# Regrouping the value products and the turned maxima in the middle steps of a cross-attention and expert kernel

## What was changed

In the middle steps TensorE does the keys ahead of value group 0; value group 1 follows group 0 at once, ahead of scores 2; scores 3 go ahead of units 8 and 9; the router's products go ahead of value group 2; group 3 follows group 2 at once, and the turned maxima come behind it. ScalarE copies the first half of the values and normalises the rows of s - 1 ahead of the rounding of the queries.

```diff
@@ ScalarE, step(s), 0 < s < B
                     exp(s, 1)
                     round_keys(s)
                     exp(s, 2)
+                    values(s, 0)
+                    normalise_x2(s)
                     round_queries(s)
-                    normalise_x2(s)
-                    values(s, 0)
                     exp(s, 3)
                     copy_x2(s)
                     if s == B - 3:
@@ TensorE, step(s), 0 < s < B
                     unit_scores(s, 3, 5)
                     b_scores(s, 1)
                     outputs(s)
+                    keys(s)
                     values(s, 0)
-                    keys(s)
+                    values(s, 1)
                     b_scores(s, 2)
                     unit_scores(s, 5, 7)
                     queries(s)
                     unit_scores(s, 7, 8)
-                    values(s, 1)
+                    b_scores(s, 3)
                     unit_scores(s, 8, 10)
-                    b_scores(s, 3)
                     turn_x2(s)
                     unit_scores(s, 10, 12)
+                    router(s)
                     values(s, 2)
-                    router(s)
+                    values(s, 3)
                     turn_maxima(s)
-                    values(s, 3)
```

## The program it belongs to

```python
def attention(q, k, v):                 # per sequence; k = v = ctx, q = layernorm(x)
    qh, kh, vh = heads(q @ W_q), heads(k @ W_k), heads(v @ W_v + b_v)
    scores = einsum('bihd,bjhd->bhij', qh, kh) / sqrt(16)
    scores = where((j < i) | (i == 0) & (j == 0), scores, -inf)
    probs = softmax(scores)
    return einsum('bhij,bjhd->bihd', probs, vh).reshape(B, S, 256) @ W_o + b_o

x = x + attention(layernorm(x), ctx, ctx)
x = x + experts(layernorm(x))           # softmax router, top 2 of 8, capacity 512, two layers with relu
```

## The kernel as it stood

| of the profiled execution | |
|---|---|
| span | 414.4 us |
| its own time beside it | 414.23 to 418.91 us over the 3 runs, median 414.64 |
| PE busy | 363.7 us, 88% |
| DVE busy | 293.7 us, 71% |
| ACT busy | 189.7 us, 46% |
| POOL busy | 213.7 us, 52% |
| PE waiting for the DMA of the turned maxima, 45 to 152 us | 0.7 us, 2 times, longest 0.5 |
| PE waiting for the split maxima (DVE), same stretch | 0.6 us, 1 time |
| PE waiting for a mask (POOL), same stretch | 0.3 us, 1 time |

### Its profile

The page is one execution under the profiler, slowest core; times in us unless marked ns, Lnnn a source line. Parts: engine busy times, 40 slices in busy tenths (PEclk is TensorE's granted clock), DMA queues, the critical chain, the costliest instruction groups (busy, mean ns, idle before and its releaser), DMA issues. The chain is left out here.

```text
span 414.4 us, 8242 instructions
## 1 busy us (share of the span) xinstructions
PE 363.7 (88%) x3024; PEld 314.2 (76%) x3046; DVE 293.7 (71%) x660; ACT 189.7 (46%) x265; POOL 213.7 (52%) x309
## 2 busy tenths in 40 slices
PE   3787889999999999986229999999999999999991
PEld 3666687878887876764118999989898898989891
DVE  6686778788887778768634777776777787776840
ACT  4434557565656566655115245263635244362400
POOL 8669866767676554262274018082644618060622
PEclk9999999999999999995556999999999999999996
DMA  8875816252707073405237019092554719040323
GB/s 208 231 196 170 215 30 171 61 163 72 205 2 202 5 196 125 150 8 165 52 79 278 0 22 279 21 261 58 191 124 137 182 31 276 15 59 2 39 28 37
DMA packets 38333, 49.17 MB, mean 119 GB/s; under 512 B 7154, under 2 KB 34196, under 8 KB 37268
## 3 DMA queue, kind: packets, MB, share of 16 engines
q1 hardware_dynamic: 29652, 34.93, 28.7%
q0 software_dynamic: 6144, 8.33, 10.8%
q10 hardware_dynamic: 2496, 5.38, 4.4%
HBM read 27.60 MB, written 8.41 MB: 87 GB/s over the span
## 5 line engine op out<-in xcount | busy, mean ns | idle before, releaser
L1843 POOL DMA_INDIRECT out_dram<-Y,scatter_idx x32 | 51.3, 1603 | 106.6 <-DVE Y L1958 91.2
L1878 ACT ACTIVATE hr<-ps,b_sb 128x512 f32<-128x512 f32 x64 | 43.2, 687 | 99.8 <-PE ps L1989 63.9
L896 DVE TENSOR_REDUCE nm<-ps 128x2 f32<-128x512 f32 (+1 forms) x96 | 62.6, 682 | 15.0 <-PE ps L1274 13.9
L2001 PE MATMUL ps<-w_hi,h_hi 128*128 128x256 f32 x224 | 63.2, 282 | 0.0
L2001 PE MATMUL ps<-w_lo,h_hi 128*128 128x256 f32 x224 | 62.6, 279 | 0.0
L2001 PE MATMUL ps<-w_hi,h_lo 128*128 128x256 f32 x224 | 62.5, 279 | 0.0
L615 ACT ACTIVATE PT<-ps 128x1536 f32<-128x1536 f32 x32 | 46.5, 1453 | 24.3 <-PE ps L1291 23.7
L1933 DVE CAST h_hi<-hr 128x512 fp32r<-128x512 f32 x60 | 27.2, 453 | 40.1 <-ACT hr L1878 40.0
L1989 PE MATMUL ps<-XT_hi,w_hi 128*128 128x512 f32 x128 | 51.7, 404 | 1.5 <-DVE XT_lo L1916 1.5
L1989 PE MATMUL ps<-XT_hi,w_lo 128*128 128x512 f32 x128 | 51.5, 402 | 0.0
L1989 PE MATMUL ps<-XT_lo,w_hi 128*128 128x512 f32 x128 | 51.4, 401 | 0.0
(11 more groups left out here) (262 smaller groups left out, 889.7 us busy)
## 6 DMA issues: line engine op xcount, KB each, us to landing
raw<-in_L_ffn_w_dram SPq DMA_DIRECT2D x12, 1024.0 KB, 8.2
raw<-in_L_ffn_w_dram ACTq DMA_DIRECT2D x4, 1024.0 KB, 6.0
c_sb<-in_ctx_dram SPq DMA_DIRECT2D x8, 256.0 KB, 3.2
out_dram<-x_all SPq DMA_DIRECT2D x8, 256.0 KB, 3.5
xn_rows<-x2n SPq DMA_DIRECT2D x7, 256.0 KB, 3.2
x_all<-in_x_dram SPq DMA_DIRECT2D x1, 1280.0 KB, 6.2
w_lo<-k_h SPq DMA_DIRECT2D x9, 128.0 KB, 2.9
w_hi<-q_h SPq DMA_DIRECT2D x9, 128.0 KB, 2.9
```

The lines of the kernel that those rows point to most:

```text
L896: dve.tensor_reduce(nm[:, tile, h:h + count], max_bank[u % 2].rearrange("p (h j) -> p h j", h=count), AX_X, ALU.max, negate=True).then_inc ...
L1843: pool.indirect_dma_start(out_rows[:, :], bass.IndirectOffsetOnAxis(ap=scatter_idx[:, ST * e + j:ST * e + j + 1], axis=0), Y[q][:, j, :], ...
L1878: act.activation(hr[c % 2][:, :], h_bank[c % 4], ACT.Relu, bias=b1_sb[q][:, c:c + 1]).then_inc(hr_ready, 1)
L2001: last = pe.matmul(y_bank[j // 2][:, (j % 2) * D:(j % 2 + 1) * D], a[c % 4][:, j * P:(j + 1) * P], w[q][:, c, :], start=(c == 0 and n == 0 ...
```

## Timing with the edit

New time over old: 1.0049, so close to no change.

The changed kernel took 417.79 us (median of 20 runs, 415.46 to 421.07) against 416.02 us for the kernel before (20 runs, 413.92 to 418.98): a ratio of 1.0049, 95% interval 1.0028 to 1.007, some 2 us more. Ratios leave out single runs that fell into a slower state of the chip, and are not the quotients of the medians. The profiled execution has a span of 417.8 us against 414.4.

What follows compares the result with a forecast made beforehand. The prediction took TensorE to set the pace in the middle steps: 414.6 - 2 (tile-shape changes) + 3.3 (DMA wait) + 1.5 (router and queries) = 417.4 us, 8 in 10 between 412.8 and 420.8.

Steps and rivals of the forecast that it cites:

- Saved by joining the value groups: TensorE, middle steps: pairing removes four tile-shape changes of about 0.1 us each, about 0.4 us a step, 2 us in five.
- The DMA of the turned maxima, plus 3.3 us: Scores 0 of the next step: 0.5 to 1.2 us of wait in each of five steps, 3.3 us more than now.
- The router's copy: Router ahead of group 2 waits for ScalarE's copy; with the later queries, 0.2 to 0.4 us a step, 1.5 in all.
- its way to the other side: DMA lands within the work left and earlier scores 3 remove the router's wait: only 2 us saved stay, about 412.6 us.
- The late queries: ScalarE's rounded queries come later; with the router's copy, 0.2 to 0.4 us of new wait a step, 1.5 in all.

## Review

### Why the prediction was right in its sum and wrong in several of its terms

The forecast was 417.4 us with a small loss; the median was 417.79 us, and the ratio of 1.0049 is a loss of 2 us against the 2.8 us forecast. The forecast started from 414.6 us, the median of three runs; from 416.02, the median of 20 runs of the kernel before, the same terms would give 418.8. The terms fared differently.

**The cause.** The change saves TensorE some switches of tile shape, 0.76 us a step, and costs it 1.04 us a step, through late queries and late turned values. What turns the balance into a loss is one operation: ScalarE copies the first half of the values (0.59 us) ahead of the rounding of the queries, so the rounding is late, VectorE's rest of the queries is late, and TensorE's turned rows wait for it in each of the five middle steps. With that copy alone put behind the rounding, the step fell from 20.57 to 20.29 us, which is the step of the kernel before, and the kernel took 415.27 us, 0.9987 of the kernel before (0.9949 to 1.0026).

**Saved by joining the value groups: right in kind, too small.** The prediction took 0.1 us for each of four changes between 128-column and 32-column products, 0.4 us a step and 2 us in all. By the spacing of starts in step 3 the last groups, router and turned maxima took 2.52 us instead of 2.92, which is 0.40 saved at that end alone. For the first pair, outputs to scores 2 took 3.94 us with one group before, and group 1 added 0.90 elsewhere (1.01 us between two score products that otherwise follow after 0.11); together they take 4.48 now, 0.36 saved. That is 0.76 us a step, 3.8 us in five. The Trainium skill, "TensorEngine Tiling (Array Packing)", Key Properties, says that a change of tiling mode drains TensorE. By that rule only the ends of a run of 32-column products pay. The trace agrees: group 1, which follows group 0, starts 0.68 us after it, while a group that is followed by 128-column products takes 0.80 us.

**The DMA of the turned maxima, plus 3.3 us: wrong, it cost nothing.** This step failed. The prediction took copy and DMA of the turned maxima to need 4.5 us in some steps and 3.8 in the others, against 3.26 us of work left for TensorE, and expected 0.5 to 1.2 us of wait in each step. (It also took the 0.46 us in brackets for the whole wait: where none falls, 3.89 us pass from the turned maxima to scores 0, 111.01 to 114.90, and not 4.06.) In the changed kernel scores 0 come 3.43 us behind the maxima, and at no scores 0 did a product wait for the DMA; one weight load did, for 0.17 us. The waits of the kernel before had made three of its steps 1.3 us longer in all, so in these two executions the term was a gain of 1.2 us, not a cost of 3.3. The chain was long in those steps of the kernel before in which its DMA was issued beside the two 256 KB stores of SyncE. SyncE's and ScalarE's issues of the kernel before, at the wait:

```profile
131.82 0.59 SPq L331 DMA_DIRECT2D xn_rows<-x2n  x1
132.09 0.65 ACTq L707 DMA_DIRECT2D w_lo<-nmT  x1
132.46 0.51 SPq L332 DMA_DIRECT2D out_dram<-x_all  x1
135.81 0.33 PEld L1288 LDWEIGHTS ps<-w_lo,w_hi 128*128 128x128 bf16 x4 [0.69 <-DMA w_lo<-nmT]
```

and of the changed kernel, in the same step:

```profile
132.55 0.60 SPq L331 DMA_DIRECT2D xn_rows<-x2n  x1
133.19 0.51 SPq L332 DMA_DIRECT2D out_dram<-x_all  x1
134.82 0.65 ACTq L707 DMA_DIRECT2D w_lo<-nmT  x1
137.37 0.42 PEld L1288 LDWEIGHTS ps<-w_lo,w_hi 128*128 128x128 bf16 x4
```

Issued between the stores, the 16 KB took 3.72 us until TensorE went on; issued 1.6 us behind the last of them, at most 2.55. How short it can be was shown by copying the second half of the values ahead of the maxima: 2.29 to 2.36 us from issue to scores 0 in three steps, with TensorE waiting some 0.2 us for it. With the 0.80 us from the turned maxima to the issue, the chain needs about 3.2 us (an estimate), and the changed kernel leaves it 3.43: the slack is only 0.27 us. That the stores are the reason is likely and not shown: the four longest times (three in the kernel before, one in a kernel with only the first pair joined and the copy of the values moved), 3.41 to 3.78 us, all belong to DMAs issued 0.08 to 0.35 us behind the first store's issue, but others issued between the two stores released scores 0 in 2.6 to 3.4 us without a wait of its products, and a kernel with the stores moved was not run.

**The router's copy: named, but free.** The prediction charged 0.2 to 0.4 us a step, 1.5 us in all, to two things together: the router ahead of group 2, since its copy stood behind exponential 3, and the later rounding of the queries. In the changed kernel the router starts 0.22 us behind the last maxima unit and waits for nothing: scores 3 moved ahead, and ScalarE reached the copy early enough to wait for TensorE. Without that move the price is real: with only the end of the step changed the router waited 1.03 us for its copy, the step took 21.06 us, and the kernel 1.0105 of the kernel before. That the earlier scores 3 could take the router's wait away stood in the prediction only as its way to the other side.

**The late queries: named, and larger.** From scores 2 to the turned rows the kernel before took 5.56 us, 4.66 without group 1's 0.90; the changed one takes 5.13, 0.47 more. The next maxima cost another 0.25 us (turned rows to the end of the units 1.56 us instead of 1.31): VectorE does the rest of the queries ahead of maxima 8 to 11. Of these 0.72 us the copy alone was worth 0.28 us a step, measured. The other 0.44 are not ScalarE's order: with the copy moved VectorE went to the rest of the queries directly behind the maximum ahead of it, and the turned rows still began 0.31 us behind the last product. Group 1, 0.80 us of other work, had stood between those products before; that its move is the reason is argued here and was not tested by itself.

**Missing from the prediction: the turned values.** With the turned maxima behind group 3, ScalarE copies the maxima first and the second half of the values after, so the turned values start 0.45 us later (1.97 us behind the projection instead of 1.52). Of it 0.18 comes back at once (turned values to scores 0 1.26 us instead of 1.44): in the kernel before, the weight loads of the turned values waited for VectorE's value bias, 1.5 us in five waits, which is now done by then. Putting the turned maxima ahead of group 3 again, with the copy also moved, brought the step to 20.12 us and the kernel to 414.28 us, 0.998 of the kernel before (0.9939 to 1.0021). The last 0.05 us of the 1.04 lie at the turned attention rows (0.48 us to the next turned rows instead of 0.43).

**Missing too: the late split in step 4.** At the end of step 4 VectorE's split of the maxima ran into a long operation of GpSimd, and TensorE's turned maxima waited 0.41 us for it; step 4 took 21.23 us, 0.66 more than its neighbours. In the kernel before there was no such wait in these steps.

By the traces the five steps thus differ by 1.4 us (five times 0.28) and 0.7 for the late split, less the 1.2 us of DMA waits that went: 0.88 us. The sum of the prediction came out by luck in good part: the 3.3 us of a wait that did not come stood in for late queries that were undersized and for two waits that were not seen, while the saving was undersized too.

**The clock is not the cause.** The profiled executions differ by 3.4 us: 0.86 ahead of the changed steps, 0.88 in them, 0.01 in the next step, 1.56 in the last attention step and 0.09 behind it. The 1.56 us are TensorE's clock, at 1.2 instead of 2.4 GHz for some 3.5 us in that one execution. Over the runs whose clock was recorded (20 of the changed kernel, 40 of the kernel before) its mean is the same for both kernels, 0.951 of full speed. So the 2 us of the medians are not the clock's. But the middle steps of the two profiled executions show only 0.88 us of them. The DMA waits of the kernel before may differ from run to run: with none in either kernel the middle steps would differ by 2.1 us (an estimate, 1.4 and 0.7 from above). How often they fall was not measured, nor whether the 0.86 us ahead of the changed steps come back in other executions, so some 1 us of the 2 us (the interval begins at 1.2) stays unplaced.

### What to carry to other kernels

When products are regrouped on a full engine, price the saving by start-to-start spacing, then walk the lists of the other engines in the new order: an early copy that nobody needs yet can hold up the one that the full engine waits for. A DMA's time from issue to release belongs to the moment of its issue, so do not take the one observed (3.7 us here) as its length once it moves (2.4 us). Look also at which wait lies right behind the one you remove: here a copy order with 0.4 us to gain had only 0.27 us of DMA slack behind it, and the kernel with that order changed took 1.008 of the kernel before.

### What the hardware showed beside this

**VectorE's small operation waits out GpSimd's large one.** At the end of step 4 every kernel in which value group 1 follows group 0 at once waited 0.4 to 1.2 us at the turned maxima, because their split into two bf16 parts came late. VectorE and GpSimd of the changed kernel there:

```profile
132.66 1.28 POOL L449 TENSOR_TENSOR x_all<-x_all,bo_bc 128x512 f32<-128x512 f32 x1
132.76 1.22 DVE L952 TENSOR_TENSOR nm_s<-nm,nm_s 128x32 bf16<-128x32 f32 x1
134.04 0.28 PE L1412 MATMUL ps<-identb,nm_s 128*32 128x128 bf16 x2 [0.41 <-DVE nm_s L952]
```

and two steps earlier:

```profile
91.58 0.19 DVE L952 TENSOR_TENSOR nm_s<-nm,nm_s 128x32 bf16<-128x32 f32 x1
```

The same 128x32 subtraction takes 0.19 us with no instruction of GpSimd beside it and 1.22 us when GpSimd's 128x512 addition has begun 0.10 us before it, and both end together, at 133.98 and 133.94. Beside a mask of GpSimd it took 0.57 us and again ended with it (kernel before, step 3: 110.96 and 110.92). The Trainium skill, "SBUF — State Buffer", SBUF: two separate sides, has VectorE, in an operation with two SBUF inputs, and a GpSimd operation that reads SBUF take their shared ports as an exclusive lock for a whole instruction; the trace agrees. The two meet at the end of step 4, by the program, because GpSimd's list for step 5 has no normalisation powers and goes straight to the addition. In the kernel before the subtraction began at 130.67, ahead of the addition at 131.19, and took 0.58 us. With the end of the step as in the kernel before and the rest of the change kept, this made step 4 take 21.59 us against 20.56 us in the others.

**The granted clock differs between executions of the same kernel.** In the changed kernel's profiled execution the granted clock was 0.50 from 180.0 to 182.6 us, right behind a wait of 0.71 us for a mask; in that of the kernel before, behind a wait of 0.72 us at the same product, it stayed at 1.00 there:

```profile
179.26 0.97 PE L1307 MATMUL ps<-PT,V 128*32 128x256 f32 x8 [0.71 <-POOL PT L457]
```

The value group takes 0.97 us here and 0.66 us at full clock. Runs of the kernel before spread from 413.91 us at a mean clock of 0.966 to 420.18 us at 0.946, more than the whole effect of the change.
